# Macaron transformer block on 8 cores: new places for every stage and every PSUM bank in a hand-written order

## The chip, the cores and the metric

The kernel runs on all 8 cores of one Trainium2 chip. Each core has five engines that run apart from each other and meet at semaphores: TensorE (PE) multiplies matrices into PSUM, VectorE (DVE), ScalarE (ACT) and GpSimd (POOL) do the elementwise work, SyncE (SP) starts transfers. The cores share nothing: each takes 2 of the 16 sequences. The metric is the device time of the slowest core in microseconds.

## The reference

The input x has 16 sequences of 512 tokens and 128 features. The whole is

```
x = x + 0.5 * ffn(layernorm(x))
x = x + recurrence(layernorm(x))
x = x + 0.5 * ffn(layernorm(x))
```

`ffn` is itself two transformer layers. In each, q, k and v come from one projection of the tokens (half of the features shifted by one token). There are 8 heads of 64; q and k are normalised to length one and rotated (rotary positions with a scale). Attention is local, in windows of 64 keys with the window before. Then come the output projection with a residual, a layer norm, and a gated GELU layer with 341 hidden features.

The recurrence takes two gates from block-diagonal products, `a = exp(-8 * gate_a * softplus(a_param))`, and computes with running products and sums over the tokens:

```
p = cumprod(a); w = x * gate_x * sqrt(1 - a*a) / p_prefix
h = p_prefix * cumsum(w)
```

## The kernel before

The work of a core is cut into tiles of 128 tokens. A *unit* is one tile of one sequence in one layer of one `ffn` call: 2 calls x 2 layers x 4 tiles x 2 sequences = 32 units, numbered 0 to 31. A *pair* is the same tile of both sequences: 16 pairs, 0 to 15. Units 0 to 15 (pairs 0 to 7) are the first call. The recurrence lies between the calls and works on pairs 4 to 7, here called its tiles 0 to 3.

A unit passes through these stages: on PE `qk` and `values` (three products per 512 columns: weights and tokens are each split in a rounded part and a remainder), on ACT `squares`, on DVE `rope_q`, `rope_k` (cosine part into `rot`, sine part into `rsin`) and `square_sums`, on POOL `rotate_q`, `rotate_k` (the sum of both parts), `clamp`, `refine` (which holds the small step `rest`) and `norm_k`, on PE `turn_q`, `turn_k` (transposes), on ACT their copies, then `scores` (PE), `row_least_0/1` (DVE: mask, scale, row minimum), `less_0/1` (POOL), `probs_0/1` (PE transposes), `exps_0/1` (ACT), `times_v0/1` (PE), `invert` and `spread` (DVE), `turn_o` (PE), `copy_out` (ACT).

A pair passes through `hi` (ACT, rounds the tokens), `lo` (POOL, the remainder `hT_lo`), and after attention `out_proj`, `residual`, `mid`, `mid_stats`, `mid_aggr`, `inverse_std`, `mid_norm`, `norm_T`, `copy_norm`, `hidden`, `gelu`, `gated`, `down`, `result`. Tokens enter a call by `y_stats`, `y_aggr`, `y_std` (POOL), `y_norm`, `y0_T`, `copy_y0`. A tile of the recurrence passes through `x_stats`, `x_aggr`, `x_std` (POOL), `x_norm`, `x_T`, `gates`, `gate_tanh`, `decays`, `multiplier`, `prefixes` (ACT), `sums_of_gate`, `gated_x`, `floor`, `weigh` (POOL), `weigh_2`, `sums`, `state`, `back`, `x2`. `sums` and `sums_of_gate` are scans over the tokens, one for each sequence (L1145); a normalisation is one operation for each sequence (L1151).

There are set-up stages that run once: `round_wq`, `round_wk`, `round_wv` (ACT) and `rest_wq`, `rest_wk` (POOL), `rest_wv` (DVE) split the weights; `rest_next` and `round_next` do it for layer 1; `rope_0`, `rope_rest` and `rope_1` scale the rotary tables, `rope_1` (L943) those of layer 1, which unit 8 is the first to need.

Nothing schedules this at run time. Each engine has a table (`PE_AT`, `ACT_AT`, `POOL_AT`, `DVE_AT`, `SP_AT`) that gives each stage of each unit or pair its place in the engine's order; `in_order` sorts by it, and the engine executes its stages in that order and waits at each for the semaphores of its inputs. A table `BANK` gives each PE stage its PSUM bank; the stage waits until the last reader of that bank is done:

```
            def free(n):
                return read.get(n, (set_p, 1))
...
                pe_once.wait_ge(*free(bank))
```

ACT keeps one table of functions at a time, and a stage that needs another one loads it first. `norms`, `exps`, `decays` and `prefixes` need the logarithm and exponential, `gelu` and `gate_tanh` the GELU set, `multiplier` the square root:

```
            def tables(name):
                if loaded[0] != name:
                    act.preload_act_table_set(name)
```

## Time and profile before

| | |
|---|---|
| median of 3 runs | 372.97 us (372.39 to 373.15) |
| profiled execution, its own time | 371.33 us |
| its span, slowest core | 369.5 us (all cores 368.8 to 369.5) |
| PE busy | 335.8 us (91%) |
| DVE busy | 317.0 us (86%) |
| ACT busy | 268.5 us (73%) |
| POOL busy | 264.4 us (72%) |

The span runs from the first to the last instruction of a core; the execution's own time also has what lies around it. Busy time is a sum over the span; the engines overlap, so what counts is which of them is full in which stretch. Matmuls are pipelined and their ends are modelled, so the distance from start to start tells what one costs. Places in the text count an engine's stages from 0, times are in us from the span's start.

### The profile page before, as it was taken

The numbers are of one execution on the slowest core, as the hardware profiler recorded it, in microseconds if no ns is written. First come the engines' busy times: TensorE is split into PE (matmuls) and PEld (weight loads), VectorE is DVE, ScalarE is ACT, GpSimd is POOL, SyncE is SP. The second block draws the span as 40 slices with busy tenths as digits, with TensorE's granted clock in tenths as the row PEclk, the third lists the DMA queues.
The fourth block names the chain that finished last, engine by engine and source line by source line (L and its number), as shares of the span: only waits on it lengthen the run. The fifth ranks groups of instructions, "written<-read, shape, count | busy, mean of one in ns | idle before, by whom it ended". The sixth has DMA issues, their size and how long they took to land.

```text
span 369.5 us, 9919 instructions; the slowest of 8 cores (368.8 to 369.5 us)
## 1 busy us (share of the span) xinstructions
PE 335.8 (91%) x3544; PEld 274.4 (74%) x3544; DVE 317.0 (86%) x1059; ACT 268.5 (73%) x553; POOL 264.4 (72%) x414
## 2 busy tenths in 40 slices
PE   0678999999999999998888778999999999999996
PEld 0457778888888888786665556788888788888874
DVE  3989799978888977988989999998978899987554
ACT  3477586978876877688889985797856996793651
POOL 4689999957977875835347886889766798886220
PEclk9989999999999999999998999999999999999999
DMA  6953100002001101000010210200010211110001
GB/s 158 311 158 85 31 19 3 14 4 58 17 17 31 30 16 32 17 2 1 2 29 0 62 31 0 60 17 11 6 33 2 56 32 32 33 28 3 17 0 43
DMA packets 8865, 13.84 MB, mean 37 GB/s; under 512 B 1264, under 2 KB 3952, under 8 KB 8816
## 3 DMA queue, kind: packets, MB, share of 16 engines
q1 hardware_dynamic: 8816, 13.21, 14.2%
q8 instruction: 28, 0.46, 0.5%
q14 instruction: 21, 0.17, 0.2%
HBM read 5.23 MB, written 0.52 MB: 16 GB/s over the span
## 4 chain that ended last, share of the span: by engine, by line
PE 62%; DVE 14%; POOL 12%; ACT 5%; issue 5%; DMA 1%; SPq 0%; DVEq 0%; POOLq 0%; ACTq 0%
PE banks L530 16%; PE banks L615 11%; PE banks L579 7%; PE banks L595 6%; PE banks L556 5%; PE banks L631 5%; PE banks L506 4%; POOL rot L884 4%; PE banks L508 3%; PE banks L507 3%; POOL S L910 2%; DVE S L1002 2%; DVE ss L991 1%; ACT L695 1%; DMA small<-in_small 1%
## 5 line engine op out<-in xcount | busy, mean ns | idle before, releaser
L884 POOL TENSOR_TENSOR rot<-rot,rsin 128x512 f32<-128x512 f32 x64 | 82.2, 1290 | 6.1 <-DVE rsin L984 6.1
L1002 DVE CUSTOM_DVE_ANT_0 S<-banks,cst,rn 128x128 f32<-128x128 f32 x256 | 72.6, 345 | 9.3 <-PE banks L557 8.7
L910 POOL TENSOR_TENSOR S<-S,mn 128x512 f32<-128x512 f32 x64 | 66.7, 1047 | 15.0 <-DVE mn L1002 14.7
L746 ACT ACTIVATE PT<-banks 128x512 f32<-128x512 f32 x64 | 37.4, 598 | 16.5 <-PE banks L530 16.2
L506 PE MATMUL banks<-wqkv_hi,hT 128*128 128x512 f32 x96 | 45.0, 469 | 4.3 <-POOL hT_lo L877 3.2
L710 ACT ACTIVATE sq<-banks 128x512 f32<-128x512 f32 x64 | 36.4, 598 | 17.2 <-PE banks L508 10.4
L695 ACT ACT_TABLE_LOAD x36 | 46.2, 1283 | 3.5 <-POOL Va L872 2.9
L984 DVE TENSOR_TENSOR rot<-banks,rope 128x512 f32<-128x512 f32 x64 | 43.6, 681 | 4.2 <-ACT sq L710 3.8
L615 PE MATMUL banks<-mT,w 128*128 128x256 f32 (+1 forms) x192 | 44.6, 382 | 0.7 <-ACT mT L689 0.7
L984 DVE TENSOR_TENSOR rsin<-banks,rope 128x512 f32<-128x512 f32 x64 | 43.5, 680 | 0.0
L530 PE MATMUL banks<-cst,rot 128*128 128x128 f32 x256 | 39.3, 281 | 3.2 <-POOL rot L884 1.8
L530 PE MATMUL banks<-cst,S 128*128 128x128 f32 x256 | 38.2, 276 | 4.0 <-POOL S L910 2.6
L508 PE MATMUL banks<-wqkv_lo,hT 128*128 128x512 f32 x96 | 39.3, 409 | 0.0
L507 PE MATMUL banks<-wqkv_hi,hT_lo 128*128 128x512 f32 x96 | 39.0, 406 | 0.0
L615 PEld LDWEIGHTS banks<-mT,w 128*128 128x128 f32 (+1 forms) x192 | 33.0, 178 | 7.9 <-ACT mT L689 1.2
L991 DVE TENSOR_REDUCE ss<-sq 128x16 f32<-128x1024 f32 x32 | 38.6, 1207 | 0.0
L579 PEld LDWEIGHTS banks<-Va,PT 128*64 128x64 f32 x512 | 32.2, 137 | 8.2 <-issue 6.2
L579 PE MATMUL banks<-Va,PT 128*64 128x65 f32 x512 | 36.4, 224 | 1.7 <-DVE rsin L984 0.8
L530 PEld LDWEIGHTS banks<-cst,rot 128*128 128x128 f32 x256 | 30.0, 144 | 9.4 <-POOL rot L884 2.7
L579 PE MATMUL banks<-Vb,PT 128*64 128x65 f32 x512 | 36.5, 224 | 0.0
L530 PEld LDWEIGHTS banks<-cst,S 128*128 128x128 f32 x256 | 29.1, 140 | 9.5 <-POOL S L910 4.4
L556 PE MATMUL banks<-KT,QT 64*64 64x128 f32 x512 | 35.1, 276 | 0.2 <-DVE rsin L984 0.2
(127 smaller groups left out, 812.1 us busy)
## 6 DMA issues: line engine op xcount, KB each, us to landing
Va<-Vb SPq DMA_DIRECT2D x56, 130.0 KB, 2.3
w_in<-in_wqkv SPq DMA_DIRECT2D x3, 256.0 KB, 5.7
w_in<-in_wqkv SPq DMA_DIRECT2D x1, 768.0 KB, 9.0
w<-in_w SPq DMA_DIRECT2D x2, 341.0 KB, 8.1
xs<-in_x SPq DMA_DIRECT2D x4, 128.0 KB, 7.3
wo<-in_wo SPq DMA_DIRECT2D x1, 512.0 KB, 7.0
rope<-in_consts SPq DMA_DIRECT2D x1, 512.0 KB, 8.7
out<-xs SPq DMA_DIRECT2D x4, 128.0 KB, 1.8
```

Of the source, the lines that this page charges most:

```text
L506: pe.matmul(o, hi, wqkv_hi[:, u.layer, cols], start=True, stop=False)
L507: pe.matmul(o, lo, wqkv_hi[:, u.layer, cols], start=False, stop=False)
L508: return pe.matmul(o, hi, wqkv_lo[:, u.layer, cols], start=False, stop=True)
L530: m = pe.transpose(banks[bank][:, P * c:P * (c + 1)], chunk, ident)
L556: pe.matmul(o[0:64], q[:, 0:64], ka, start=True, stop=True)
L579: m = pe.matmul(banks[bank][keys, (DH + 1) * h:(DH + 1) * (h + 1)], PT[:, u.par, half, h, keys], v[:, u.seq, u.tile, 4 * half + h, :], sta ...
L615: m = pe.matmul(banks[bank][0:rows, WIDE * n:WIDE * (n + 1)], w1[:, p.layer, HID * n + first:HID * n + first + rows], mT[:, p.par, :], sta ...
L695: act.preload_act_table_set(name)
L884: pool.tensor_tensor(c4[:, heads], c4[:, heads], s4[:, heads, 1::-1, :], ALU.add).then_inc(po_add, 1)
L910: pool.tensor_tensor(s4, s4, least, ALU.subtract).then_inc(po_S, 1)
L984: m = dve.tensor_tensor(buf[:, u.par, 512 * n:512 * (n + 1)].rearrange("p (h d) -> p h d", d=DH), q3, table, ALU.mult)
L1002: m = dve.tensor_tensor_reduce(S[:, u.par, half, h % 4, :], banks[bank_of("scores", u.n, e)][:, P * j:P * (j + 1)], mask, rn[:, u.n % 4, h ...
```

## The change

Most numbers in the order tables of PE, ACT, POOL and DVE are new, and most digits of `BANK`; `SP_AT` stays. Compared place by place, 319 of PE's 429 stages stand elsewhere, 275 of ACT's 355, 194 of POOL's 276 and 260 of DVE's 386, most of them by a few places. The functions of the stages, and what each waits for besides its bank, are the same. Some lines of the tables:

```diff
 PE_AT
-         values="4 6 9 12 16 27 30 59 81 85 103 115 130 145 153 165 213 223 225 234 253 256 269 284 300 326 330 340 "
+         values="4 6 12 19 21 32 33 49 86 91 104 117 129 143 160 171 224 227 230 238 255 261 282 286 306 320 335 "
 ACT_AT
-         decays="159 173 187 203",
-         multiplier="163 177 194 205",
+         decays="164 173 192 207",
+         multiplier="166 178 196 208",
...
-         round_wk="4",
+         round_wk="3",
 POOL_AT
-         rope_1="32")}
+         rope_1="65")}
 DVE_AT
-         rest_wv="8",
-         rope_0="7",
+         rest_wv="13",
+         rope_0="6",
```

The order of ACT holds 36 table loads before and 35 after: between `multiplier` of tile 2 and `gate_tanh` of tile 3 there is no exponential any more, and `decays` of tile 3 comes behind `exps_1` of unit 16.

**POOL, the first 65 places.** Before, `rope_1` (L943) stands between the three steps of `refine` of unit 3 and its `norm_k` (L903):

```order
L884 TENSOR_TENSOR rot<-rot,rsin 128x512
L892 TENSOR_TENSOR rv<-half_rn,ss 128x16
L894 TENSOR_SCALAR rest<-rv 128x16
L897 TENSOR_TENSOR rn<-rest,rn 128x16
L943 TENSOR_TENSOR rope<-rope,small 128x1024
L903 TENSOR_TENSOR rot<-rot,rn 128x512
L910 TENSOR_TENSOR S<-S,mn 128x512 x3
L888 TENSOR_SCALAR ss<-ss 128x16
```

After, it stands behind `less_0` of unit 6 (the last L910 ahead of it), where `less_1` of unit 5 and `lo` of pair 4 (L877) come just before:

```order
L920 TENSOR_TENSOR nmr<-nm,rs 128x2
L910 TENSOR_TENSOR S<-S,mn 128x512 x2
L877 TENSOR_TENSOR hT_lo<-Y,hT 128x256
L910 TENSOR_TENSOR S<-S,mn 128x512
L943 TENSOR_TENSOR rope<-rope,small 128x1024
L910 TENSOR_TENSOR S<-S,mn 128x512
L892 TENSOR_TENSOR rv<-half_rn,ss 128x16
```

`rope_1` moved from place 32 to 65; what stood behind it on POOL up to there moved one place forward.

**DVE, the first 25 us.** Before, behind `y_aggr` (L1132) of tile 1 come the table of tile 0 (L1088), `rest_wv` (L1081), the statistics of tile 2 and only then `rope_q` of unit 0 (L984 twice), `square_sums` (L991):

```order
L1132 BN_AGGR ymv<-yst 128x2 x2
L1088 TENSOR_TENSOR rope<-rope,small 128x256
L1081 TENSOR_TENSOR wqkv_lo<-w_in,wqkv_hi 128x512
L1127 BN_STATS yst<-xs 128x6 x2
L1132 BN_AGGR ymv<-yst 128x2 x2
L984 TENSOR_TENSOR rot<-banks,rope 128x512
L984 TENSOR_TENSOR rsin<-banks,rope 128x512
```

After, `rope_q` of unit 0 comes behind the table and `y_aggr` of tile 1:

```order
L1127 BN_STATS yst<-xs 128x6 x2
L1088 TENSOR_TENSOR rope<-rope,small 128x256
L1132 BN_AGGR ymv<-yst 128x2 x2
L984 TENSOR_TENSOR rot<-banks,rope 128x512
L984 TENSOR_TENSOR rsin<-banks,rope 128x512
L1127 BN_STATS yst<-xs 128x6 x2
L991 TENSOR_REDUCE ss<-sq 128x16
L1132 BN_AGGR ymv<-yst 128x2 x2
L984 TENSOR_TENSOR rot<-banks,rope 128x512
L984 TENSOR_TENSOR rsin<-banks,rope 128x512
L1081 TENSOR_TENSOR wqkv_lo<-w_in,wqkv_hi 128x512
```

`rest_wv` moved behind `rope_k` of unit 0, and the statistics of tile 2 lie on both sides of `square_sums` of unit 0. On PE the stage that reads the weights' remainder of `rest_wv` is the first `values`.

**DVE, the last tile of the recurrence.** Before, `sums` of tile 3 (L1145) stands behind `spread` of unit 16 (L1022), `rope_k` of unit 19 (L984 twice), `weigh_2` (L1190) and `invert` of unit 17 (L1015):

```order
L1022 TENSOR_TENSOR O<-banks,rinv 128x512
L984 TENSOR_TENSOR rot<-banks,rope 128x512
L984 TENSOR_TENSOR rsin<-banks,rope 128x512
L1190 TENSOR_TENSOR R_gx<-R_gx,R_rec 128x256
L1015 RECIPROCAL rinv<-banks 128x8
L1145 SCALAR_TENSOR_TENSOR R_S<-R_gx,R_S,zero_col 128x128 x2
L1022 TENSOR_TENSOR O<-banks,rinv 128x512
L1200 TENSOR_TENSOR R_h<-R_pc,R_S 128x256
```

After, `square_sums` of unit 19 (L991) comes ahead of it, and `rope_k` of unit 19 behind `state` (L1200):

```order
L991 TENSOR_REDUCE ss<-sq 128x16
L1190 TENSOR_TENSOR R_gx<-R_gx,R_rec 128x256
L1145 SCALAR_TENSOR_TENSOR R_S<-R_gx,R_S,zero_col 128x128 x2
L1200 TENSOR_TENSOR R_h<-R_pc,R_S 128x256
L984 TENSOR_TENSOR rot<-banks,rope 128x512
L984 TENSOR_TENSOR rsin<-banks,rope 128x512
L1015 RECIPROCAL rinv<-banks 128x8
```

`rope_k` of unit 19, for whose end POOL's `rotate_k` of unit 19 waits, moved from three stages ahead of the scans to two stages behind them.

## Rows read from the trace of the kernel before

**Rows 1.** Busy time of each engine by stretch; PE, PEld, DVE, ACT, POOL, granted clock.

```profile
20.00:64.40 44.40, 41.19 (x472) 32.89 (x470) 40.59 (x132) 31.32 (x69) 41.80 (x58) 0.96 0.20 49
64.40:150.00 85.60, 85.55 (x938) 72.93 (x939) 73.66 (x255) 66.44 (x138) 65.46 (x102) 1.00 0.10 24
150.00:181.00 31.00, 28.26 (x319) 22.94 (x317) 27.89 (x95) 24.79 (x48) 15.51 (x26) 1.00 0.03 6
181.00:200.00 19.00, 15.24 (x71) 11.22 (x71) 17.36 (x52) 16.56 (x36) 10.78 (x20) 0.98 0.06 14
200.00:216.00 16.00, 12.95 (x127) 9.10 (x125) 16.00 (x55) 15.66 (x26) 12.87 (x18) 0.92 0.16 36
216.00:240.00 24.00, 20.01 (x231) 15.94 (x232) 23.82 (x72) 15.87 (x39) 18.76 (x30) 1.00 0.15 35
240.00:350.00 110.00, 110.00 (x1303) 92.94 (x1302) 95.00 (x331) 82.69 (x172) 84.72 (x130) 1.00 0.10 23
350.00:369.50 19.50, 15.35 (x73) 11.54 (x71) 9.61 (x28) 7.30 (x16) 2.62 (x8) 1.00 0.07 20
```

**Rows 2.** Timeline of PE: start us, us busy, line, idle before and releaser.

```profile
10.53 0.79 PE L506 MATMUL banks<-wqkv_hi,hT 128*128 128x512 f32 x1 [2.48 <-POOL hT_lo L877]
...
17.32 0.66 PE L530 MATMUL banks<-cst,rot 128*128 128x128 f32 x4 [1.78 <-POOL rot L884]
...
26.64 0.40 PE L506 MATMUL banks<-wqkv_hi,hT 128*128 128x512 f32 x1
...
27.34 0.39 PE L506 MATMUL banks<-wqkv_hi,hT 128*128 128x512 f32 x1
```

**Rows 3.** Timeline of DVE in the first 20 us.

```profile
13.39 0.68 DVE L1081 TENSOR_TENSOR wqkv_lo<-w_in,wqkv_hi 128x512 fp32r<-128x512 f32 x1
...
13.99 0.48 DVE L1127 BATCH_NORM_STATS2 yst<-xs 128x6 f32<-128x128 f32 x2
...
14.67 0.66 DVE L984 TENSOR_TENSOR rot<-banks,rope 128x512 f32<-128x512 f32 x1
...
19.63 0.47 DVE L1127 BATCH_NORM_STATS2 yst<-xs 128x6 f32<-128x128 f32 x2
```

**Rows 4.** Timeline of ACT in the first 20 us.

```profile
9.59 1.13 ACT L689 ACTIVATE wqkv_hi<-w_in 128x512 fp32r<-128x512 f32 x2
```

**Rows 5.** POOL's and DVE's timelines, and line L894 (min/median/max ns).

```profile
43.32 2.40 POOL L943 TENSOR_TENSOR rope<-rope,small 128x1024 f32<-128x1024 f32 x1
...
34.73 1.74 DVE L1092 TENSOR_TENSOR wqkv_lo<-w_in,wqkv_hi 128x1536 fp32r<-128x1536 f32 x1
...
L894 POOL TENSOR_SCALAR rest<-rv x32: 202/203/1617, 19.9 to 330.9; 128x16 f32<-128x16 f32 x32
```

**Rows 6.** Timeline of DVE: normalisation pairs (L1151) and scan pairs (L1145).

```profile
27.09 0.60 DVE L1151 TENSOR_SCALAR yn<-xs,ymv,yrs 128x128 f32<-128x128 f32 x2
...
195.03 1.62 DVE L1151 TENSOR_SCALAR yn<-xs,ymv,yrs 128x128 f32<-128x128 f32 x2
...
202.75 1.58 DVE L1151 TENSOR_SCALAR xn<-xs,xmv,xrs 128x128 f32<-128x128 f32 x2
...
204.25 0.84 DVE L1145 TENSOR_TENSOR_SCAN R_S<-R_gx,R_S,zero_col 128x128 f32<-128x128 f32 x2
...
222.17 2.75 DVE L1145 TENSOR_TENSOR_SCAN R_S<-R_gx,R_S,zero_col 128x128 f32<-128x128 f32 x2
```

**Rows 7.** Timeline of POOL beside them.

```profile
195.26 1.30 POOL L884 TENSOR_TENSOR rot<-rot,rsin 128x512 f32<-128x512 f32 x1
...
202.92 1.32 POOL L884 TENSOR_TENSOR rot<-rot,rsin 128x512 f32<-128x512 f32 x1
...
221.81 2.83 POOL L884 TENSOR_TENSOR rot<-rot,rsin 128x512 f32<-128x512 f32 x2
```

**Rows 8.** Table loads of ACT (min/median/max ns).

```profile
L695 ACT ACT_TABLE_LOAD  x36: 1283/1283/1283, 2.9 to 350.0; - x36
```

**Rows 9.** The chain that ended last, in the tail: start us, us, what.

```profile
355.83 0.39 ACT mT L689
```

More of the change, by code:

```diff
@@ new lines @@
+    PAIR: dict(out_proj="47 60 88 115 136 161 185 209 253 279 311 325 365 389 411 417",
+         mid="55 66 93 119 140 165 189 211 259 283 317 330 369 393 415 420",
+         norm_T="61 72 99 132 148 176 195 215 267 292 326 336 375 404 418 423",
+         hidden="64 83 101 138 156 181 197 216 274 296 328 338 379 416 421 425",
+         down="70 85 107 142 158 184 201 218 278 301 332 344 388 419 422 427"),
+    BETWEEN: dict(x_T="178 196 210 226",
+         gates="182 198 214 228",
+         back="200 213 232 249"),
@@ new lines @@
+    PAIR: dict(hi="4 12 16 31 72 86 100 128 179 189 217 225 244 265 289 304",
+         mid_norm="60 68 91 112 127 150 165 182 232 255 276 286 320 339 349 352",
+         copy_norm="62 71 92 118 131 152 167 183 237 256 281 288 323 343 350 353",
+         gelu="65 78 94 123 137 155 169 185 241 260 283 293 326 348 351 354"),
+    BETWEEN: dict(copy_x="154 168 180 198",
+         gate_tanh="156 170 184 199",
+         decays="164 173 192 207",
+         multiplier="166 178 196 208",
+         prefixes="159 174 191 210"),
@@ L116 @@
-    PAIR: dict(lo="2 11 17 29 63 78 95 110 141 149 168 180 197 216 228 245",
-         inverse_std="49 59 75 96 111 123 133 142 179 200 217 226 253 273 274 275"),
-    BETWEEN: dict(x_std="124 134 139 150",
-         weigh="135 140 151 166"),
-    NORMS: dict(y_std="0 4 5 12 138 144 162 176"),
+    UNIT: dict(rotate_q="5 12 22 26 37 44 49 55 68 75 84 92 101 108 116 127 143 151 156 168 177 186 190 199 208 218 224 "
+                  "234 237 244 251 259",
+         rotate_k="8 15 24 31 38 46 50 59 69 79 87 97 103 111 118 128 146 154 161 171 179 188 196 203 210 221 225 "
+                  "235 242 247 256 262",
+         clamp="6 13 23 29 39 45 47 57 71 74 86 93 100 113 119 130 144 150 159 170 182 187 191 198 205 219 227 236 "
+               "240 250 257 265",
+         refine="9 16 25 32 40 48 54 67 72 78 88 95 102 115 120 131 147 153 166 174 184 189 195 202 213 220 231 238 "
+                "241 252 260 266",
+         norm_k="10 19 27 34 43 53 56 70 73 80 90 98 104 117 121 132 148 157 167 176 185 192 201 204 216 222 233 "
+                "239 248 253 261 268",
+         less_0="18 28 35 41 52 61 64 81 83 89 99 106 112 122 126 136 158 163 172 181 193 206 209 212 223 229 243 "
+                "249 258 264 269 272",
+         less_1="20 30 36 42 58 62 66 82 85 91 105 107 114 123 129 137 160 164 175 183 194 207 211 214 228 232 246 "
+                "254 263 267 271 273"),
@@ new lines @@
+    PAIR: dict(residual="52 63 84 103 118 139 160 192 254 274 295 307 338 356 370 374",
+         mid_stats="56 65 85 106 123 142 161 193 256 278 299 311 341 358 371 375",
+         mid_aggr="57 66 86 107 124 144 162 194 257 279 300 312 342 359 372 376",
+         gated="64 79 94 121 135 155 176 206 270 287 310 320 350 373 377 382",
+         result="69 81 97 125 136 158 183 209 273 290 314 323 357 379 381 384"),
+    BETWEEN: dict(x_stats="145 164 188 213",
+         x_aggr="146 165 189 214",
+         x_norm="150 169 191 217",
+         one_less="167 190 216 233",
+         sums_of_gate="157 180 205 227",
+         floor="159 182 207 236",
+         gated_x="168 179 204 229",
+         weigh_2="173 195 220 240",
+         sums="174 196 221 241",
+         state="175 197 223 242",
+         x2="177 200 225 245"),
@@ L159 @@
+    NORMS: dict(y_stats="0 5 9 19 178 201 228 247",
+         y_aggr="1 7 11 20 181 203 230 249",
+         y_norm="2 14 16 25 186 208 234 252"),
     ONCE: dict(least_a="3",
[L160 to L162 removed]
+         rest_wv="13",
+         rope_0="6",
+         norm_of_w1="29",
          softplus="4",
[L164 to L165 removed]
+         rest_next="27"),
+    LAST: dict(x_after="138 163 187 212 378 380 383 385")}
```

188 lines of the change are left out of this document (71 added, 117 removed).

## The prediction

> **What bounds the kernel now.** I read the table of stretches first, then the timelines of the engines in the stretches where TensorE isn't full, then the chain that ended last. The table [rows 1] splits the span into kinds. From 64.4 to 150 us and from 240 to 350 us PE is busy 85.55 of 85.60 us and 110.00 of 110.00 us at a granted clock of 1.00. There the time is PE's work, which the change leaves as it is, so nothing can be won there, only lost. What can be won lies in three places.
>
> The start, up to 64.4 us. PE begins its projections at 10.53 us, after 2.48 us idle on POOL's `hT_lo`, and waits 1.78 us on POOL's rotation at 17.32 us [rows 2]. From 20 to 64.4 us POOL is busy 41.80 of 44.40 us, PE 41.19, DVE 40.59 [rows 1]: POOL leads, with PE and DVE 0.6 and 1.2 us behind it. The clock averages 0.96 there, which is 3.6 us at 1.2 instead of 2.4 GHz (44.4 x 0.04 / 0.5).
>
> The recurrence between the two calls, 150 to 240 us. PE is busy 28.26 of 31.00, 15.24 of 19.00, 12.95 of 16.00 and 20.01 of 24.00 us. It idles 13.5 us in all. DVE is busy 17.36 of 19.00 us, then 16.00 of 16.00, then 23.82 of 24.00 [rows 1]: DVE bounds this part, with ACT beside it (15.66 of 16.00 us from 200 to 216).
>
> The tail, from 350 us: PE 15.35 of 19.50 us [rows 1]. Most of the rest is the last dependency chain.
>
> **The change, part by part.** No operation and no shape changes, so the profiled execution's 371.33 us (span 369.5 and 1.83 around it) moves only by idle time, by operations that hold each other up, and by clock. The new banks change which earlier reader a PE stage waits for. In 64.4 to 150 us PE lost 0.05 us to all waits together [rows 1], so I cost the banks at nothing, which PE's queue of ready work hides. If that cover is gone, a bank wait costs what its reader takes, some 0.55 us for a copy of 128x512 (two take 1.13 us [rows 4]). The queue of SP keeps its order, so no transfer moves in it.
>
> Start, first step: DVE. `rope_q` of unit 0 begins at 14.67 us, right behind the remainder of the value weights (13.39 us) and the statistics of tile 2 (13.99 us) [rows 3]. Both now stand behind it, so it can begin where the remainder did, at 13.39 us. Its input is late too: ACT now rounds the K weights before `hi` of pair 0. Two such roundings take 1.13 us [rows 4], one 0.55, so `hT`, PE's first projection (10.53 us [rows 2]) and the first square come 0.55 us later. In before the value-weight remainder and the statistics hid such a delay; now `rope_q` begins by that at about 13.4 us, just without loss. That is 1.28 us won. The weight remainder comes back behind `rope_k` of unit 0 (13.39 to 13.99 us, 0.60), and the statistics of tile 3 (19.63 us, 0.47, and their aggregation) move behind `rope_k` of unit 1, some 0.7 with it. DVE's head start at unit 1 is 1.28 + 0.7 - 0.60 = 1.4 us.
>
> The returned remainder also meets POOL's rotation of unit 0. An operation of two SBUF inputs on DVE holds POOL back: the `rest` step of 32 takes 203 ns, and 1617 ns once, under the DVE operation of 1.74 us at 34.73 us [rows 5]. So `rotate_k` of unit 0 ends up to 0.6 us later than it could. The Trainium skill, Advanced Engine Details and Errata, section VectorE Performance Modes, says that GpSimd instructions and VectorE's two-port instructions block each other; that speaks against this one step, and by it the first unit would give back 0.6 of the 1.4.
>
> Start, second step: POOL. `rope_1` (2.40 us at 43.32 us [rows 5]) leaves place 32 for place 65. POOL leads to 64.4 us, so its chain becomes 2.40 us shorter there. What is late next is DVE: 3.8 us idle in the stretch, and its first 1.4 us are the head start. Hence the start gives between 0 (the head start lost to the rotation and to `hT`) and 3.8 us (44.40 - 40.59, all of DVE's idle time); I take the head start, **1.4 us**, since DVE is the second bound and nothing more is taken from it. `rope_1` itself must end before `rope_q` of unit 8. It now follows `less_0` of unit 6, past 64.4 us, in a stretch in which POOL is busy 65.46 of 85.60 us [rows 1]. I cost it at nothing there, hidden in POOL's idle time; at most it costs its own 2.40 us, if the gap comes too late for unit 8.
>
> Recurrence, first step: meetings of DVE and POOL. Where DVE's normalisation of two 128x128 halves is alone it takes 0.60 us, a pair of scans 0.84 us. The same pairs take 1.62 us at 195.03, 1.58 us at 202.75 and 2.75 us at 222.17 us [rows 6], each time with a POOL rotation of 1.30, 1.32 and 2.83 us (two) beginning beside it [rows 7]. The excess is 1.02 + 0.98 + 1.91 = 3.9 us of DVE time in the stretch that DVE bounds. In the new orders `y_norm` of tile 1 stands one `gated_x`, a scan pair and `floor` behind its `y_std`, while `rotate_k` of unit 16 comes right behind that same `y_std` and so runs before it. `x_norm` of tile 3 waits for an `x_std` that now stands behind `rotate_q` of unit 17. The scans `sums` of tile 3 stand ahead of `rope_k` of unit 19, so the second rotation can't be there yet. All three lose their partner, or half of it.
>
> Recurrence, second step: ACT. With `decays` of tile 3 behind the exponentials of unit 16 and `gate_tanh` right behind `multiplier` of tile 2, one of 36 table loads falls away; each takes 1.283 us [rows 8]. ACT had 0.34 us idle from 200 to 216 us [rows 1], so without this the DVE gain there would stop at ACT. The Trainium skill, ScalarE: Activation LUTs, section What ACT_TABLE_LOAD costs, gives 1283 ns for the load, and about 2.66 us with a drain; by that a switch would weigh 1.38 us more.
>
> Together the two steps give at most 3.9 us, and at least -1.9 us, one new meeting as long as the longest now. POOL is busy 10.78 of 19.00, 12.87 of 16.00 and 18.76 of 24.00 us [rows 1], 57 to 80 in 100, so about half of what is freed will meet something else: **2.0 us**.
>
> Tail: `mid` of pair 14 moves ahead of `hidden` of pair 13. So its normalised input is ready before `hidden` of pair 14 is due, which in before waited out ACT's 0.39 us copy [rows 9]. But `mid_norm` of pair 15 now stands behind `gelu` of pair 14, one pair later the same wait. Between 0 and 0.4 us; **0.2 us**.
>
> Sum: 1.4 + 2.0 + 0.2 = 3.6 us. 371.33 - 3.6 = 367.7 for a profiled execution. The median shown, 372.97, lies 1.64 above this profile's own time, so the forecast for the median is 372.97 - 3.6 = **369.4 us**.
>
> **The rivals.**
>
> *The meetings only move.* DVE stays full from 200 to 240 us whatever stands where; the freed 3.9 us are met by other POOL work, and the start's head start is eaten by the rotation under the weight remainder (0.6) and by the later `hT` (0.55). Left: 1.4 - 1.15 + 0.2 = 0.45 us; 372.5 us. For it: POOL's share above. Against it: the places of three known meetings come apart by order, not by luck. 0.15.
>
> *The filler is gone* (slower). `values` of a unit is three projections, 0.70 us from start to start (26.64 to 27.34 us [rows 2]). In PE's order of before, `values` of units 3 to 6 stand at places 12, 16, 27 and 30, well ahead of their use, and those of units 16 to 18 at 213, 223 and 225, in the recurrence; now they stand at 19, 21, 32 and 33, and at 224, 227 and 230. PE executes in order, so where its next stage isn't ready it idles, and with PE full from 64.4 to 150 and from 240 us on, the filler is then paid as well. Seven of 0.70 us are 4.9 us; less the 3.6 won, +1.3 us: 374.3 us. It decides from 3.6 / 0.70, so five of the seven on the path. For it: 13.5 us of idle PE in the recurrence. Against it: there DVE bounds, not PE, and at the start the earlier POOL gives PE other work. 0.20.
>
> *The switch is dearer.* If a table switch holds ACT 1.38 us longer than its row, the one saved gives that too where ACT is at 15.66 of 16.00 us: 369.4 - 1.4 = 368.0 us. Against it: ACT's idle time in that window is 0.34 us, and the last two gate tiles put several loads into it, so no idle time of 1.38 us can lie beside each. That is the rule of the page named above; the trace doesn't bear it out. 0.03.
>
> **How the numbers follow.** The forecast has 0.62, the rivals 0.15, 0.20 and 0.03. About 0.2% (0.75 us) is what a measurement of this kernel can tell from no change. The forecast and the dearer switch are faster, 0.65; the moved meetings are within the bound, 0.15; the lost filler is slower, 0.20. All bounds at their best would be 3.8 + 3.9 + 0.4 = 8.1 us (364.9), which needs every one; about 6 us, the terms half way from my value to their bound (2.6 + 3.0 + 0.3), is as far as I go: 367.0 us. Upward the range takes in the second rival and most of the third: 373.9 us.
>
> **What the profile of after would show.** Right: PE's first turn about 1.2 us ahead of 17.32 us; PE's idle time from 20 to 64.4 us below 3.2 us or the stretch's last stage over a microsecond earlier; normalisation pairs near 0.60 us and the last scan pair below 1.7 us in the recurrence; 35 table loads; PE full again about 3 us earlier than at 240 us, and the same distance at the end. Wrong: new PE waits between 64 and 150 us, `rope_q` of unit 8 waiting for `rope_1`, a granted clock clearly under 0.92 and 0.98 in 181 to 216 us, or scans and normalisations long beside other POOL operations.

## The result

The changed kernel is faster by 0.63%: the ratio of its runs to those of the kernel before is 0.9937, with a 95% interval of 0.9911 to 0.9963. That is 2.35 us of 372.97, and 1.4 to 3.3 us by the interval. Six of its nine runs were disturbed (385 to 407 us) and are left out; the other three took 371.31, 371.07 and 368.89 us, beside 371.96 to 373.15 us of the kernel before. The forecast was 369.4 us, or 3.6 us less, a little more than the interval allows; by the ratio it is 370.6.

### The profile page after: what moved, and what is told of

The parts are those of the page before. It is cut to its first block, busy times and chain, and to the rows that moved or that the text cites. A ratio compares the mean times of both kernels' runs of the same rounds, so it can differ in the third digit from the quotient of the medians.

```text
span 369.5 us, 9923 instructions; the slowest of 8 cores (366.1 to 369.5 us)
## 1 busy us (share of the span) xinstructions
PE 341.4 (92%) x3544; PEld 279.5 (76%) x3544; DVE 315.0 (85%) x1059; ACT 267.9 (73%) x552; POOL 264.1 (71%) x414
## 4 chain that ended last, share of the span: by engine, by line
PE 78%; DVE 15%; issue 2%; DMA 1%; POOL 1%; ACT 1%; SPq 0%; DVEq 0%
PE banks L530 22%; PE banks L615 10%; PE banks L579 8%; PE banks L556 8%; PE banks L595 8%; PE banks L506 6%; PE banks L508 5%; PE banks L507 5%; PE banks L631 5%; DMA small<-in_small 1%; DVE S L1002 1%; DVE rot L984 1%; DVE rsin L984 1%; DVE ss L991 1%; DVE yn L1151 1%
## 5 line engine op out<-in xcount | busy, mean ns | idle before, releaser
L910 POOL TENSOR_TENSOR S<-S,mn 128x512 f32<-128x512 f32 x64 | 66.3, 1042 | 8.1 <-DVE mn L1002 7.5
L506 PE MATMUL banks<-wqkv_hi,hT 128*128 128x512 f32 x96 | 46.0, 479 | 5.8 <-POOL hT_lo L877 3.8
L695 ACT ACT_TABLE_LOAD x35 | 44.9, 1283 | 3.5 <-POOL Va L872 2.9
L984 DVE TENSOR_TENSOR rot<-banks,rope 128x512 f32<-128x512 f32 x64 | 43.6, 681 | 4.0 <-ACT sq L710 1.7
L984 DVE TENSOR_TENSOR rsin<-banks,rope 128x512 f32<-128x512 f32 x64 | 43.5, 679 | 0.0
L530 PE MATMUL banks<-cst,S 128*128 128x128 f32 x256 | 39.4, 283 | 0.9 <-DVE mn L1002 0.7
L991 DVE TENSOR_REDUCE ss<-sq 128x16 f32<-128x1024 f32 x32 | 38.7, 1210 | 1.2 <-ACT sq L710 1.0
L556 PE MATMUL banks<-KT,QT 64*64 64x128 f32 x512 | 36.6, 284 | 1.9 <-ACT KT L689 0.9
L530 PEld LDWEIGHTS banks<-cst,rot 128*128 128x128 f32 x256 | 30.9, 145 | 8.3 <-POOL rot L903 3.2
L557 PE MATMUL banks<-KT,QT 64*64 64x128 f32 x512 | 36.7, 285 | 0.0
```

Of the source, the lines that this page charges most:

```text
L506: pe.matmul(o, hi, wqkv_hi[:, u.layer, cols], start=True, stop=False)
L530: m = pe.transpose(banks[bank][:, P * c:P * (c + 1)], chunk, ident)
L556: pe.matmul(o[0:64], q[:, 0:64], ka, start=True, stop=True)
L910: pool.tensor_tensor(s4, s4, least, ALU.subtract).then_inc(po_S, 1)
L984: m = dve.tensor_tensor(buf[:, u.par, 512 * n:512 * (n + 1)].rearrange("p (h d) -> p h d", d=DH), q3, table, ALU.mult)
```

## The profile after, beside the profile before

The first view is the span and mean granted clock of each core, after the change.

```profile
core 0: 366.1 us, clock 0.995
core 1: 368.9 us, clock 0.970
core 2: 366.8 us, clock 0.991
core 3: 366.3 us, clock 0.988
core 4: 366.2 us, clock 0.991
core 5: 366.7 us, clock 0.991
core 6: 369.5 us, clock 0.970
core 7: 367.5 us, clock 0.988
```

Read this before anything else. The slowest core spans 369.5 us, exactly as before the change, so the two profiled executions (371.33 and 371.31 us) show no gain at all. But before, all eight cores lay between 368.8 and 369.5; now six lie at 366.1 to 367.5, and two, with a clock of 0.970, far above them. The kernel gained some 2.3 us on a typical core, and two cores lost it again in the start. I therefore read a typical core, 5, and take medians over the eight. The columns of the table of stretches are as in [rows 1]; the last line is core 6's.

```profile
20.00:64.40 44.40, 42.00 (x480) 34.59 (x481) 42.20 (x136) 32.03 (x70) 41.01 (x60) 0.97 0.25 64
64.40:150.00 85.60, 85.48 (x938) 72.00 (x938) 73.52 (x257) 66.46 (x137) 67.31 (x102) 1.00 0.10 22
150.00:181.00 31.00, 28.29 (x318) 23.16 (x316) 27.52 (x103) 25.73 (x52) 15.83 (x27) 1.00 0.03 6
181.00:200.00 19.00, 15.66 (x71) 10.75 (x69) 17.17 (x44) 16.14 (x35) 12.56 (x22) 1.00 0.00 0
200.00:216.00 16.00, 12.25 (x134) 9.55 (x135) 15.89 (x55) 12.29 (x22) 12.10 (x16) 0.89 0.23 54
216.00:240.00 24.00, 22.31 (x262) 17.72 (x260) 23.08 (x73) 19.28 (x42) 19.28 (x33) 1.00 0.15 35
240.00:350.00 110.00, 109.98 (x1272) 93.16 (x1271) 93.44 (x332) 83.58 (x172) 82.83 (x129) 1.00 0.09 21
...
20.00:64.40 44.40, 43.17 (x466) 35.79 (x467) 40.30 (x119) 29.92 (x65) 38.82 (x55) 0.85 0.24 63
```

PE is still full from 64.4 to 150 and from 240 us on. ACT has room from 200 to 216 us, 12.29 of 16.00 against 15.66. A fixed stretch can't say where time was won, since other stages now lie in it. Better marks are the places in PE's order at which both kernels have executed the same set of stages. The ends of these places, worked out from the timelines as medians over the eight cores:

| PE's places done | end before | end after | won in this part | idle in this part, before and after |
|---|---|---|---|---|
| 75 | 76.75 | 76.08 | 0.67 | 13.8, 14.6 |
| 177 | 155.08 | 154.35 | 0.06 | 0.1, 0.0 |
| 196 | 171.54 | 168.55 | 2.26 | 2.2, 0.3 |
| 206 | 179.98 | 178.20 | -1.21 | 0.3, 1.4 |
| 267 | 239.50 | 237.39 | 0.33 | 12.3, 9.9 |
| 429 (last) | 366.39 | 364.06 | 0.22 | 1.4, 1.3 |

So the start gave 0.67 us, the full stretch nothing, the recurrence 2.26 - 1.21 + 0.33 = 1.38 us, and the tail 0.22: 2.33 us in all, which is the ratio's 2.35. The large gain and the loss behind it are partly one thing seen twice. Place 185 is also common to both orders: from 75 to 185 the change wins 1.02 us (86.53 us before, 85.51 after), and from 185 to 206 only 0.09 (16.71 and 16.62), as the stages in between changed places with each other.

The start, PE's timeline on core 5 (it answers to [rows 2]; the columns are those):

```profile
7.56 0.69 PE L530 MATMUL banks<-cst,yn 128*128 128x128 f32 x2 [7.56 <-DMA small<-in_small]
11.18 0.79 PE L506 MATMUL banks<-wqkv_hi,hT 128*128 128x512 f32 x1 [2.93 <-POOL hT_lo L877]
16.66 0.66 PE L530 MATMUL banks<-cst,rot 128*128 128x128 f32 x4 [0.26 <-POOL rot L884]
18.74 0.50 PE L506 MATMUL banks<-wqkv_hi,hT 128*128 128x512 f32 x1 [1.42 <-DVE wqkv_lo L1081]
```

The first operation of PE waits for a transfer whose landing varies by core (6.0 to 7.8 us), so intervals are counted from it. From it to the first turn it is 9.10 us here, 9.95 in [rows 2] (17.32, from a first operation at 7.37 in the same timeline). The wait for the rotation has shrunk from 1.78 to 0.26 us. A wait of 1.42 us for `wqkv_lo` has come behind it: `values` of unit 0 now waits for the remainder that moved back.

The late `hT` reaches DVE by way of POOL. `rest_wk` stands right behind `lo` of pair 0 on POOL, so it is late by as much, and it holds one small step of `softplus` on DVE (L1119, which reads two SBUF operands) until it ends. DVE and POOL on core 5, before:

```profile
11.00 0.23 DVE L1119 TENSOR_TENSOR decay<-decay 128x1 f32<-128x1 f32 x1
...
9.94 1.28 POOL L954 TENSOR_TENSOR wqkv_lo<-w_in,wqkv_hi 128x512 fp32r<-128x512 f32 x1
```

And after:

```profile
11.62 0.74 DVE L1119 TENSOR_TENSOR decay<-decay 128x1 f32<-128x1 f32 x1
...
11.08 1.27 POOL L954 TENSOR_TENSOR wqkv_lo<-w_in,wqkv_hi 128x512 fp32r<-128x512 f32 x1
```

The recurrence. These rows are the kernel before, core 5, at places that [rows 6, 7] leave out: DVE and POOL at 153 us, two more long pairs of DVE, and a wait of PE.

```profile
153.15 2.28 DVE L1151 TENSOR_SCALAR xn<-xs,xmv,xrs 128x128 f32<-128x128 f32 x2 [0.22 <-POOL xrs L925]
...
154.08 2.49 POOL L884 TENSOR_TENSOR rot<-rot,rsin 128x512 f32<-128x512 f32 x2
...
209.54 1.59 DVE L1145 TENSOR_TENSOR_SCAN R_G<-R_gate,R_G,one_col 128x128 f32<-128x128 f32 x2
...
215.72 2.06 DVE L1151 TENSOR_SCALAR yn<-xs,ymv,yrs 128x128 f32<-128x128 f32 x2
...
169.71 0.44 PE L530 MATMUL banks<-cst,nb 128*128 128x128 f32 x2 [1.46 <-ACT nb L759]
```

And after the change, core 5: that pair, then the pairs that answer to [rows 6], and in a fence of its own the grouped line of the table loads ([rows 8]; busy us and mean ns).

```profile
154.07 0.60 DVE L1151 TENSOR_SCALAR xn<-xs,xmv,xrs 128x128 f32<-128x128 f32 x2
...
193.98 0.59 DVE L1151 TENSOR_SCALAR yn<-xs,ymv,yrs 128x128 f32<-128x128 f32 x2
200.50 0.60 DVE L1151 TENSOR_SCALAR xn<-xs,xmv,xrs 128x128 f32<-128x128 f32 x2
204.68 1.53 DVE L1145 TENSOR_TENSOR_SCAN R_S<-R_gx,R_S,zero_col 128x128 f32<-128x128 f32 x2
210.14 1.82 DVE L1145 TENSOR_TENSOR_SCAN R_G<-R_gate,R_G,one_col 128x128 f32<-128x128 f32 x2
215.10 1.77 DVE L1151 TENSOR_SCALAR yn<-xs,ymv,yrs 128x128 f32<-128x128 f32 x2
220.68 0.86 DVE L1145 TENSOR_TENSOR_SCAN R_S<-R_gx,R_S,zero_col 128x128 f32<-128x128 f32 x2
```

```profile
L695 ACT ACT_TABLE_LOAD x35 | 44.9, 1283 | 3.5 <-POOL Va L872 2.9
```

The three meetings that the prediction named have come apart: 0.59, 0.60 and 0.86 us. One new one has come (the scans at 204.68, 1.53 instead of 0.84), and two that it didn't name have stayed long (the scans at 210.14 and `y_norm` at 215.10, 1.82 and 1.77 us, before 1.59 and 2.06). The `x_norm` pair of tile 0 at 153 us, which it didn't name either, went from 2.28 us to 0.60, nearly as large a change as the largest named one. PE's 1.46 us wait for `nb` is gone too, but PE now idles for 1.4 us from place 196 to 206. The L894 step, 1617 ns at its longest before [rows 5], now has a mean of 205 ns.

## The experiments

The theories at this point. **Theory A**: *meetings* of DVE and POOL (one holds the other up while both run) set the recurrence, and the start gave half of its due since `hT` is late. **Rivals**: PE's own order filled the idle time; or the table load did. Below, "the typical core" is the median over cores; stage names are followed by their unit or pair. Stages of the recurrence go by their pair too (`x_norm` 4 is that of tile 0), and those by which tokens enter the first call count from -4 (tile 0) to -1 (tile 3). The experiments' kernels write their place tables in more lines, so a line number there is 31 higher (L1182 is L1151). "The stretch to place N" runs from the place named before it in the table above.

| run | edit | median us, and before on the same chip | ratio (95%) |
|---|---|---|---|
| e1_start | before, with the new orders to 79 us | 372.42, 371.72 | 1.0016 (1.0004 to 1.0029) |
| e2_mid | before, with the new orders from 79 to 165 us | 373.16, 371.72 | 1.0030 (1.0017 to 1.0043) |
| e3_from165 | before, with the new orders from 165 us | 372.01, 371.72 | 1.0001 (0.9991 to 1.0012) |
| e4_hi_first | after, `hi` 0 back ahead | 368.46, 371.72 | 0.9910 (0.9893 to 0.9927) |
| e5_pool_apart | before, two POOL stages moved | 373.82, 374.88 | 0.9962 (0.9945 to 0.9979) |
| e6_pool_back | after, the same two moved back | 376.96, 374.88 | 1.0048 (1.0032 to 1.0063) |
| e7_ropek19 | after, `rope_k` 19 back ahead | 370.53, 374.88 | 0.9892 (0.9877 to 0.9907) |
| e8_hi_wv | e4, and `rest_wv` ahead of `rope_q` 0 | 372.20, 374.88 | 0.9927 (0.9912 to 0.9942) |
| e9_pool_back2 | after, one POOL stage back | 373.78, 371.72 | 1.0040 (1.0021 to 1.0060) |
| e10_sums_apart | before, the meeting at 222 us apart | 374.94, 371.72 | 1.0074 (1.0052 to 1.0096) |
| e11_apart_all | before, e5 and e10 together and more of POOL moved | 376.80, 371.72 | 1.0130 (1.0111 to 1.0149) |
| e12_norms17 | after, one table load back | 372.80, 371.72 | 1.0027 (1.0013 to 1.0042) |

### Thirds of the change

```diff
-all four orders: places of the kernel before
+e1: new up to PE 79, ACT 69, POOL 66, DVE 76; then before
+e2: before; new up to PE 186, ACT 159, POOL 131, DVE 160; then before
+e3: before up to those; then new to the end
```

> The new orders and banks up to unit 8 (PE place 79, ACT 69, POOL 66, DVE 76), the orders and banks of before from there. In the two profiles the typical core (median of eight) ends qk of unit 8 at 80.35 us before and 79.72 us after, 0.63 us earlier. Theory (the start gives a head start that PE, full from there on, keeps): span of the typical core 369.1 - 0.6 = 368.5 us, time 0.1 to 0.2% under before. Rival 1 (the prediction's size for the start): 1.4 us, 367.7 us. Rival 2 (what is won at the start is lost again by a longer stretch of low granted clock): some cores show a mean clock near 0.97 and a span 2 to 3 us over the others, and the time is not below that of before.

> Only the middle is new: orders and banks of after from unit 8 to 165 us (PE place 79 to 186), before and behind it those of before. PE is full there in both profiles. Theory (a stretch in which PE is full gives nothing and costs nothing, so new banks and new places are free there): within 0.3 us of before, 369.1 us for the typical core. Rival (the better separated normalisation at 154 us, 2.28 us before and 0.60 after, is on the path, and the milestones show 0.63 us at unit 8 but 1.69 us at the end of down of pair 5): about 1 us less, 368.1 us.

> The orders and banks of before up to 165 us (PE place 186), those of after from there: most of the recurrence, the second call and the tail. Theory (the recurrence gains because DVE and POOL meet less): between down of pair 5 (-1.69 us) and the end (-2.33 us) the typical core gains only 0.64 us, so 368.4 us. Rival (the prediction's 2.0 us, which the milestones hide because the start of after already used part of it): 367.1 us or less.

None of the parts gains anything, though the whole does. The ends of PE's places say why. e1_start is 0.79 us ahead at place 75 (75.96 us), about as much as the whole change, but its stretch from 75 to 94 takes 16.05 us, against 15.30 before and 15.45 after: the head start is spent at once behind the cut, and its last matmul ends at 366.45 us (366.39 before). e2_mid gets a new wait at its first cut, where PE takes 17.0 us from place 75 to 94, this row of PE on core 5:

```profile
79.84 0.47 PE L537 MATMUL banks<-wqkv_hi,hT 128*128 128x512 f32 x1 [1.44 <-DVE mn L1033]
```

From place 94 to 185 it then wins 1.20 us (71.23 us before, 70.03 there), as its rival had it, and behind its second cut PE is idle 2.23 us instead of 1.50. e3_from165 loses 1.05 us from place 185 to 206, where its cut lies (17.76 us instead of 16.71). Then it repeats the whole's later parts, 0.27 us from 206 to 267 and 0.20 behind, and ends 0.4 us late. A cut through four queues leaves each engine with the work that suits another neighbour, and the seams cost 0.75 us in e1, 1.7 and 0.8 in e2 and 1.05 in e3, as much as a part gives or more. Such thirds can't price parts; moving one or two stages can, and the rest is done so.

### The start: `hi` ahead of `round_wk`

```diff
 ACT of the changed kernel
-round_wq 0, exp_of_a 0, copy_y0 -4, round_wk 0, hi 0, squares 0
+round_wq 0, exp_of_a 0, copy_y0 -4, hi 0, round_wk 0, squares 0
```

> The kernel of after with one swap on ACT: hi of pair 0 ahead of round_wk, as before. PE's first projection, 0.67 us later in after than before, should begin 0.5 us earlier. Theory (DVE still has its own work until 13.4 us, so the late hT costs nothing): span of a typical core within 0.2 us of after's 366.7 us. Rival (the later start is on the path): 0.4 to 0.5 us less than after. In both, cores with a mean clock near 0.97 can still be there; if they are gone, the PE's idle time in the start sets them.

This one stage gives 368.46 us, the lowest median of all. Its interval and the changed kernel's overlap, so the profiles have to tell the two apart. The starts of all runs can be pooled, since six have the start of before and six that of after, 48 cores each. Medians, counted from PE's first operation: to its first projection 3.18 us before, 3.78 after, 3.01 in e4; to the first turn 10.15, 9.24 and 8.49; to the end of place 75 69.84, 68.93 and 68.24. The start of the change gives 0.91 us, and 1.60 with `hi` ahead. From place 75 on e4 and the changed kernel take the same time within 0.05 us. So the late `hi` cost 0.69 us: the rival holds, and the theory that it costs nothing fell.

It wasn't the projection that `rope_q` 0 waited for. With the start of after, the first projection of unit 0 is done 1.13 us before `rope_q` 0 begins and its square 0.50 us before (medians), and DVE is never idle just before it. DVE itself is late. From the end of `softplus` to `rope_q` 0 it takes 0.83 us instead of 2.18, about what the moved stages give. But `softplus` ends at 5.70 us after PE's first operation instead of 5.13 (4.97 in e4), since its step under `rest_wk` takes 0.75 us (0.23 before and in e4). That step ends within 0.02 us of the end of `rest_wk` on 46 of the 48 cores with the start of before and on 47 of 48 with that of after. It is one more meeting of DVE and POOL.

### The value weights' remainder

```diff
 DVE, on top of e4_hi_first
-rope_0 0, y_aggr -3, rope_q 0, y_stats -2, square_sums 0, y_aggr -2, rope_k 0, rest_wv 0
+rope_0 0, rest_wv 0, y_aggr -3, rope_q 0, y_stats -2, square_sums 0, y_aggr -2, rope_k 0
```

> The changed kernel with hi of pair 0 ahead of round_wk (as in e4_hi_first, 368.46 us) and besides rest_wv (0.60 us on DVE) right behind rope_0, ahead of rope_q of unit 0. In e4_hi_first PE waits 1.41 us at 17.3 us for wqkv_lo, which rest_wv writes, and 0.57 us for rot. Theory A (that wait sets the start): it goes, rope_q of unit 0 comes 0.6 us later, and the start ends 0.5 to 0.9 us earlier: about 367.8 us. Theory B (the start is bound by the work of POOL and DVE, not by this wait; the time goes into the next wait for rot, yn or KT): PE's last matmul before 52 us within 0.3 us of e4_hi_first's 51.04, and the same time as e4_hi_first within 0.3 us, or 0.6 us later where rope_q sets it.

The gain that Theory A expected didn't come, but the run doesn't test it cleanly. The wait for `wqkv_lo` is gone, and the first turn comes 2.12 us later than in e4 (10.61 us after PE's first operation) and waits 2.38 us for the rotation; place 75 ends 2.44 us later (70.68). The edit puts `rest_wv` ahead of its own input: ACT rounds the value weights behind the first square in the new order (ahead of it in the kernel before), so DVE idles 1.33 to 1.45 us for them on all eight cores. With 0.6 us for the remainder itself that is the 2.12 us. The clock is low too, 0.50 to 0.59 from 18 to 30 us on seven of the eight cores, but from the turn to place 75 e8 takes only 0.32 us more than e4. Core 5, the wait of DVE and that of PE, then the stretch with its clock:

```profile
13.75 0.69 DVE L1112 TENSOR_TENSOR wqkv_lo<-w_in,wqkv_hi 128x512 fp32r<-128x512 f32 x1 [1.45 <-ACT wqkv_hi L720]
...
17.16 0.68 PE L561 MATMUL banks<-cst,rot 128*128 128x128 f32 x4 [2.38 <-POOL rot L915]
```

```profile
18.00:30.00 12.00, 10.13 (x63) 7.19 (x61) 10.62 (x34) 8.26 (x21) 11.05 (x17) 0.59 0.40 122
```

How the first 20 us are laid decides not only when PE starts but, on some cores, at which clock it runs next. What the wait for `wqkv_lo` is worth stays open.

### The meeting at 153 us

```diff
 POOL of the kernel before (e5)
-inverse_std 5, x_std 4, less_1 13, rotate_q 15, rotate_k 15, less_0 14
+less_1 13, inverse_std 5, x_std 4, less_0 14, rotate_q 15, rotate_k 15
 POOL of the changed kernel, e6 (both back) and e9 (one back)
-less_1 13, inverse_std 5, x_std 4, less_0 14, rotate_q 15, rotate_k 15
+e6: inverse_std 5, x_std 4, less_1 13, rotate_q 15, rotate_k 15, less_0 14
+e9: less_1 13, inverse_std 5, x_std 4, rotate_q 15, rotate_k 15, less_0 14
```

> The kernel before with two stages of one engine moved, nothing else: on POOL, less_1 of unit 13 goes ahead of inverse_std 5, and less_0 of unit 14 goes from behind rotate_k 15 to ahead of rotate_q 15, as POOL has them after the change. less_0 14 waits for a DVE operation that stands behind the normalisation x_norm 4, so POOL can't start the two rotations (2.49 us) beside x_norm 4 any more. Theory A (the meeting of DVE and POOL at 153.4 us is what the recurrence lost there): the x_norm 4 pair takes 0.60 instead of 2.28 us, DVE's work behind it (gated, sums_of_gate, Ym at 165.07) is 1.0 to 1.7 us earlier, PE's idle time between 155 and 171.5 us falls from 2.2 to about 1 us and the end comes 0.7 to 1.7 us earlier: about 370.5 us against 371.7. Theory B (PE's own order and the table load that now stands behind mid_norm 6 gave the 2.3 us at 155 to 171.5 us): the pair is short, but PE's idle time stays within 0.3 us and so does the time.

> The reverse on the changed kernel: on POOL alone, less_1 13 goes back behind x_std 4 and less_0 14 back behind rotate_k 15, as before the change. Theory A: the x_norm 4 pair takes about 2.3 instead of 0.60 us, the PE place that ends at 171.5 before and 168.6 after the change comes 1 to 1.7 us later, and the end 0.7 to 1.7 us later than the changed kernel's (typical core 364.1 us for the last matmul, so 364.8 to 365.8). Theory B: the pair is long, the last matmul stays at 364.1 within 0.3 us.

> e6_pool_back moved two stages, and less_1 13 behind inverse_std 5 made a wait of its own (PE idle 3.63 us for S at 157.9 us), so that its x_norm 4 pair stayed at 0.59 us. Here only less_0 14 goes back behind rotate_k 15 in the changed kernel. Theory A (the meeting): the rotations start at once behind x_std 4, the x_norm 4 pair takes about 2.3 instead of 0.60 us and the stretch of PE that takes 85.5 us in the changed kernel (from its place 75 to 185, ending at 161.6 us) takes 86.2 to 87.2; the end comes by as much later. Theory B (the 1.2 us in e5_pool_apart came of something else that POOL then does earlier): the stretch stays at 85.5 within 0.2 us.

e5 bears out Theory A. The pair takes 0.60 us, and PE's wait for `xn` (0.66 us at 155.5) is gone. Cores 0 to 3 took 1.7 us more than the others from place 75 to 185 and 1.05 us more behind place 267, so I read cores 4 to 7: from place 75 to 185 they take 85.35 us instead of 86.54, every later stretch is as before within 0.03 us, and so the 1.19 us reach the end whole. The ratio says 1.4 us. Two stages on one engine give half of what the whole change does, and all of what it wins from place 75 to 206 (1.02 + 0.09 us). The wait for `nb` is still there in e5 (1.45 us).

e6 came out slower than either theory said, for a reason of its own: `less_1` 13 behind `inverse_std` 5 waits for DVE's statistics, and PE for it, 3.62 us at 156.79 (core 5). The pair stayed at 0.60 us. It doesn't test the meeting. e9 does. DVE, POOL and PE on core 5:

```profile
154.90 2.51 DVE L1182 TENSOR_SCALAR xn<-xs,xmv,xrs 128x128 f32<-128x128 f32 x2
...
154.82 2.50 POOL L915 TENSOR_TENSOR rot<-rot,rsin 128x512 f32<-128x512 f32 x2
...
157.46 0.44 PE L561 MATMUL banks<-cst,xn 128*128 128x128 f32 x2 [1.80 <-DVE xn L1182]
```

The pair lasts exactly as long as the two rotations beside it, 0.60 us of work in 2.51. The stretch from place 75 to 185 takes 87.4 us instead of 85.5 on seven cores, later ones are unchanged, and the typical core's last matmul ends 1.45 us later from a start that was 0.45 us earlier: 1.9 us lost by one stage. In the measured time it is more (373.78 us), as one core also had the low clock at the start (span 372.8, the others at most 369.6). The Trainium skill, Advanced Engine Details and Errata, section VectorE Performance Modes, says that GpSimd instructions and VectorE's two-port instructions block each other; the trace agrees with it in this row.

### The meetings that the prediction named

```diff
 e7, DVE of the changed kernel
-square_sums 19, weigh_2 7, sums 7, state 7, rope_k 19
+square_sums 19, rope_k 19, weigh_2 7, sums 7, state 7
 e10, the kernel before: DVE, and POOL
-rope_k 19, weigh_2 7, invert 17, sums 7        | lo 10, rotate_q 19, rotate_k 19
+weigh_2 7, invert 17, sums 7, rope_k 19        | rotate_q 19, lo 10, rotate_k 19
 e11 = e5 + e10 and on POOL
-y_std 5, clamp 16 ... x_std 7, weigh 6, clamp 17, rotate_q 17
+clamp 16, y_std 5 ... clamp 17, rotate_q 17, x_std 7, weigh 6
```

> The changed kernel with one DVE stage moved back: rope_k of unit 19 ahead of weigh_2 7 and the scan sums 7, as before the change, so that the scan again stands beside POOL's rotation. Theory A (the meetings that the prediction named are worth about half of what they add): the scan pair takes about 2.75 instead of 0.86 us and the end comes about 1 us later, the last matmul of the typical core at 365.1 us. Theory B (at 220 us the delay is lost in PE's other work, since the rotation of unit 19 is then earlier and fills PE): the scan is long, the end moves by less than 0.3 us.

> The kernel before, with the dearest of the three meetings that the prediction counted taken apart and nothing else: on DVE rope_k 19 behind sums 7, on POOL rotate_q 19 ahead of lo 10, so that no rotation stands beside the scan pair of sums 7. Theory A (the prediction: about half of the 1.91 us excess reaches the end): the pair takes 0.85 to 1.2 instead of 2.74 us and PE's stretch that takes 14.5 us before (its places 240 to 256, ending at 230.8 us) takes 13.2 to 13.8; the end 0.7 to 1.3 us earlier. Theory B (PE has other work or other waits there): the pair is short and the stretches to 239.5 us change by less than 0.3 us in sum.

> The kernel before with all placements of POOL that keep it from DVE's pairs: those of e5_pool_apart and of e10_sums_apart, and besides clamp 16 ahead of y_std 5, and clamp 17 and rotate_q 17 ahead of x_std 7, as POOL has them after the change (the meetings of 195.03 and 202.75 us). Theory A: 1.2 us of e5_pool_apart, 1 us of e10_sums_apart and about 1 us of the other two, so 3 us at the end, more than the changed kernel's 2.3: the meetings explain the recurrence. Theory B: the gains stop at 1.2 us (PE's length from place 206 to 267, 59.52 us before and 59.13 after, stays above 59.0).

In e7 the scan pair stayed at 0.86 us, against both theories: POOL has `lo` 10 and `clamp` 19 ahead of `rotate_k` 19, which began at 223.49 us, after the scans (221.28). So the new place of `rope_k` 19 isn't what keeps them apart; POOL's order is. From place 231 to 267 PE takes 32.2 to 33.0 us on the eight cores, against 31.9 to 32.2 after the change, so the edit costs something there. Its ratio is the best of all, but it rests on four runs, on another chip than the changed kernel's own, and with this profile it gives no ground to call the edit a gain.

In e10 and e11 the theory fell. Each row is one of core 5: e10's scans and PE's wait behind them, and then e11's normalisations and the scans next to the second.

```profile
221.53 1.88 DVE L1176 TENSOR_TENSOR_SCAN R_S<-R_gx,R_S,zero_col 128x128 f32<-128x128 f32 x2
...
224.74 0.63 PE L561 MATMUL banks<-cst,O 128*128 128x128 f32 x4 [2.34 <-DVE rsin L1015]
```

```profile
193.22 1.63 DVE L1182 TENSOR_SCALAR yn<-xs,ymv,yrs 128x128 f32<-128x128 f32 x2
...
203.22 0.59 DVE L1182 TENSOR_SCALAR xn<-xs,xmv,xrs 128x128 f32<-128x128 f32 x2
203.74 2.68 DVE L1176 TENSOR_TENSOR_SCAN R_S<-R_gx,R_S,zero_col 128x128 f32<-128x128 f32 x2
```

e10 shortens the scans only to 1.88 us, since the first rotation and `lo` 10 now run beside them, and the later `rope_k` 19 keeps PE waiting 2.34 us (1.44 before). The stretch from place 240 to 256 takes 16.76 us instead of 14.49. One core took 15.00: it waits 2.35 us at the same place but keeps its clock. The other seven got a low clock right behind the wait:

```profile
core 3: us, PE busy (x) PEld busy (x) DVE busy (x) ACT busy (x) POOL busy (x), PEclk, DMA share, GB/s
224.00:232.00 8.00, 7.47 (x69) 6.29 (x70) 7.69 (x28) 4.42 (x11) 4.63 (x8) 1.00 0.00 0
...
core 5: us, PE busy (x) PEld busy (x) DVE busy (x) ACT busy (x) POOL busy (x), PEclk, DMA share, GB/s
224.00:232.00 8.00, 7.26 (x57) 6.03 (x58) 6.18 (x20) 3.29 (x8) 2.83 (x6) 0.79 0.00 0
```

So in this stretch the edit itself cost 0.5 us and the clock up to 1.8. In e11 the 1.19 us of e5 are there again (85.35 us), but the rotation that left `x_norm` 7 (0.59 us), with `norm_k` behind it, met the scans (2.68 instead of 0.85). The moved `clamp` 16 did nothing for `y_norm` 5 (1.63 us at 193.22, as before), so the meeting of 195.03 us was never tried apart. From place 206 to 267 e11 takes 64.97 us instead of 59.52, part of it clock, and its last matmul ends 4.2 us later than before. Here taking a meeting apart only paid where nothing else stood to meet.

### The table load

```diff
 ACT of the changed kernel
-copy_k 16, norms 17, squares 18, multiplier 6, values 16
+copy_k 16, squares 18, multiplier 6, norms 17, values 16
```

> The changed kernel with one ACT stage moved back: norms 17 behind multiplier 6, as before the change, which brings one table load of 1.28 us back on ACT in the recurrence (36 instead of 35). Theory A (a switch on ACT is paid in full there, as the prediction had it in its 2.0 us): the stretch of 27.17 us (PE places 206 to 231, ending at 205.4 us) grows by 0.6 to 1.3 us and the end by as much. Theory B (ACT has room there; DVE is the bound): under 0.2 us.

ACT, core 5 of e12, and PE's wait for the copy behind them; the last row is the same wait after the change.

```profile
200.12 1.28 ACT L726 ACT_TABLE_LOAD   x1
201.41 0.42 ACT L835 ACTIVATE R_m<-R_m 128x256 f32<-128x256 f32 x1
201.85 1.28 ACT L726 ACT_TABLE_LOAD   x1
203.14 0.22 ACT L747 ACTIVATE lns<-ss 128x16 f32<-128x16 f32 x1
...
204.48 0.50 PE L537 MATMUL banks<-wqkv_hi,hT 128*128 128x512 f32 x1 [2.10 <-ACT Vb L720]
```

```profile
202.48 0.50 PE L506 MATMUL banks<-wqkv_hi,hT 128*128 128x512 f32 x1 [0.64 <-ACT Vb L689]
```

The second load and the three small operations that now stand behind it are in the way of a copy that PE waits for: 2.10 us instead of 0.64. PE's stretch from place 206 to 231 takes 30.3 us instead of 27.2, 3.1 us more, of which 1.5 is idle time and the rest a lower clock (0.75 from 202 to 208 us, where the changed kernel has 1.00). The next stretches give almost none of it back, and the last matmul ends 2.9 us later. That is the price of the load, and of the later `norms` 17, in the new order; what the load cost in the old one wasn't tried. The expectation of 0.6 to 1.3 us was right in kind and too small. No drain shows: the row behind the load begins 0.01 us after it. The Trainium skill, ScalarE: Activation LUTs, section What ACT_TABLE_LOAD costs, gives 1283 ns for the load, and every row has that; the 2.66 us with a drain, on which a rival rested, isn't seen here.

## Why the prediction was right, and where it was wrong

The direction was right, and the forecast of 369.4 us lies 1.2 us below the 370.6 that the ratio gives: 3.6 us were forecast and 2.35 came. Part of that closeness is luck, since most of the recurrence's gain came from a place that the prediction left out. Term by term:

**Start, 1.4 us forecast, 0.67 measured** at place 75 (0.91 in the pooled runs). Two steps failed. The first is "now `rope_q` begins by that at about 13.4 us, just without loss". `hT` was late as forecast (0.60 us, forecast 0.55), and the projection was indeed ready in time. But `rope_q` 0 began 0.96 us earlier and not 1.28, as the late `rest_wk` held DVE for 0.5 us in `softplus`, a meeting that the prediction put at nothing. With `hi` ahead (e4) it began 1.69 us earlier. The second is the sum 1.28 + 0.7 - 0.60 = 1.4 us at unit 1. It counts the statistics of tile 2 as gone, but they only moved from ahead of `rope_q` 0 to ahead of `rope_k` 0. So DVE's head start shrank to 0.41 us at the end of `rope_k` 0 and was 0.47 at `rope_q` 1 (1.20 in e4). By place 75 it had grown again, to 0.91 and 1.60, by something that no run takes apart; that 1.60 is near the forecast is luck. A wait of 1.42 us of `values` 0 for the moved remainder was missed besides; e8 can't say what it cost.

**`rope_1` and the banks, forecast nothing; measured 0.06 us** between places 75 and 177. They cost nothing there. What `rope_1`'s absence gives the start wasn't tried by itself.

**Recurrence, 2.0 us forecast, 1.38 measured.** The kind of cause was right and the place wrong. The first step that failed is "The excess is 1.02 + 0.98 + 1.91 = 3.9 us": it counted the three meetings from 181 us on, in the stretches in which DVE is full, and left out the pair at 153 us (excess 1.68), as DVE was busy 27.89 of 31.00 us there [rows 1]. That one is worth 1.19 us (e5) to 1.9 us (e9), so it accounts for nearly all that the recurrence won ahead of place 206. The second is that DVE's time from 181 us on counts by half. On core 5 its pairs there stood 6.1 us over the time that they take alone (3.9 counted, and the two at 209.54 and 215.72 left out), and 2.8 us after the change. These 3.3 us, with the table load, gave 0.33 us from place 206 to 267. The load alone is worth more than that by e12, so the rest of the new order there gave nothing or cost time; and e10 and e11 show that two of the counted meetings weren't to be had by themselves. Which part of the new order loses what the load wins stays open. Here a DVE operation at the head of the chain to PE counted nearly in full although the engine idled later, and those in the full stretch mostly let the next one wait.

**Tail, 0.2 forecast, 0.22 measured** behind place 267, which is luck in part: 0.13 us of it came by place 415 (348.86 us), ahead of the tail that was meant, and 0.09 behind it. The wait for the copy that the forecast rests on is gone as foreseen (0.47 us on core 5 before, none after).

**The rivals.** *The meetings only move* is what happened from 181 us on: a new one at 204.68 us and a net of 0.33 us. *The filler is gone* isn't seen as a loss of its own: the 1.21 us lost between places 196 and 206 only take back what was won just ahead of them (PE idle 1.75 us from 185 to 206 before, 1.65 after). But no experiment moved `values` alone, and it may be part of what was lost from 206 on. *The dearer switch* isn't seen.

**What was foreseen of the profile.** Seen: 35 loads, the named pairs at 0.59 to 0.60 us, last scans below 1.7, 2.4 us of idle PE from 20 to 64.4 us (core 5), no new PE waits from 64 to 150. Seen in part: the first turn earlier (0.91 us in the pooled runs, forecast 1.2). Not seen: PE full 3 us earlier (2.1). Among the signs of a wrong forecast stood a granted clock under 0.92 from 200 to 216 us: it is 0.89 on core 5 and 0.84 on core 6. Pairs that are long beside other work of POOL stood there too, and three are (204.68, 210.14 and 215.10 us). What the prediction had no term for is the clock of single cores in the start, which made the profiled execution's slowest core as slow as before.
